# Four graph layers on one core: the attention layer's last unit and the column sums of the next weights stand one pair of steps later

**Trace summary.** The page is one execution under the profiler, slowest core; times in us unless marked ns, Lnnn a source line. Parts: engine busy times, 40 slices in busy tenths (PEclk is TensorE's granted clock), DMA queues, the critical chain, the costliest instruction groups (busy, mean ns, idle before and its releaser), DMA issues. The chain is left out here.

```text
span 893.9 us, 13952 instructions
## 1 busy us (share of the span) xinstructions
PE 859.6 (96%) x5260; PEld 534.4 (60%) x5260; DVE 586.4 (66%) x1566; ACT 465.3 (52%) x635; POOL 124.2 (14%) x275
## 2 busy tenths in 40 slices
PE   1999999999999999999999999999999999999996
PEld 1879888985445455545544554586455555575565
DVE  5678978879875767766776787676534344465434
ACT  2666566657886958868777788653100000000122
POOL 1000100102000131132022112121100000010222
PEclk9999999999999999999999999999999999999999
DMA  9998676311010000100100000000000000000011
GB/s 320 367 395 327 219 271 232 90 13 30 13 13 1 2 12 1 13 1 1 12 1 1 7 1 0 4 2 1 0 1 1 1 1 1 1 2 1 33 58 64
DMA packets 24205, 56.13 MB, mean 63 GB/s; under 512 B 7757, under 2 KB 17099, under 8 KB 21579
## 3 DMA queue, kind: packets, MB, share of 16 engines
q1 hardware_dynamic: 24138, 55.24, 18.9%
HBM read 51.81 MB, written 3.42 MB: 62 GB/s over the span
## 5 line engine op out<-in xcount | busy, mean ns | idle before, releaser
L925 PE MATMUL sum<-zone,xs 128*128 128x512 f16 (+1 forms) x1092 | 232.0, 364 | 0.6 <-DVE zt L1168 0.6
L818 PE MATMUL sum<-adj_t,xs 128*128 128x256 fp8e4 (+1 forms) x1688 | 227.9, 292 | 0.7 <-DVE adj_t L1229 0.7
L818 PEld LDWEIGHTS sum<-adj_t,xs 128*128 128x128 f16 x1688 | 164.4, 98 | 48.5 <-issue 1.0
L925 PEld LDWEIGHTS sum<-zone,xs 128*128 128x128 f16 x1092 | 106.7, 98 | 113.2 <-DVE zt L1168 1.1
L1395 DVE TENSOR_TENSOR zone<-zone 128x1024 f16<-128x1024 f32 (+1 forms) x91 | 104.3, 1147 | 96.5 <-ACT zone L549 96.5
L908 PE MATMUL sum<-adj_t,xs 128*128 128x512 fp8e4 (+1 forms) x728 | 158.9, 364 | 0.0
L549 ACT ACTIVATE zone<-zone 128x1024 f16<-128x1024 f32 (+1 forms) x91 | 90.1, 990 | 92.9 <-PE sum L925 84.2
L1385 DVE SCALAR_TENSOR_TENSOR zone<-zone,columns,adj_t 128x512 f32<-128x512 f32 (+1 forms) x182 | 120.9, 706 | 0.8 <-issue 0.7
L908 PEld LDWEIGHTS sum<-adj_t,xs 128*128 128x128 f16 x728 | 71.2, 98 | 74.0 <-ACT zt L626 0.2
L483 ACT ACTIVATE zone<-slb,columns 128x512 f32<-128x512 f32 (+1 forms) x182 | 114.5, 677 | 0.3
L388 POOL TENSOR_TENSOR little<-little 128x2 f32<-128x2 f32 x52 | 15.9, 306 | 613.7 <-DVE little L1241 362.0
(11 more groups left out here) (191 smaller groups left out, 860.4 us busy)
## 6 DMA issues: line engine op xcount, KB each, us to landing
zone<-in_adj_dram SPq DMA_DIRECT2D x19, 1663.5 KB, 7.8
adj_t<-in_adj_dram SPq DMA_DIRECT2D x4, 1536.0 KB, 12.9
out_dram<-x SPq DMA_DIRECT2D x6, 512.0 KB, 2.9
x<-in_x_dram SPq DMA_DIRECT2D x2, 1280.0 KB, 7.7
zone<-in_adj_dram SPq DMA_DIRECT2D x2, 832.0 KB, 8.6
zone<-in_adj_dram SPq DMA_DIRECT2D x2, 831.5 KB, 11.8
slb<-sl_rows SPq DMA_DIRECT2D x6, 256.0 KB, 4.6
zone<-in_adj_dram SPq DMA_DIRECT2D x1, 1455.6 KB, 8.5
```

What stands on the lines that cost most here:

```text
L818: ins = mm(bank[:, f, 0:width], parts[:, 2 * q + mi, part, f * P:(f + 1) * P], adj_t[:, 2 * q + mi, start:start + width], start=(is_first ...
L925: ins = mm(PA[:, f, 0:width], xs[:, 2 * q + mi, part, f * P:(f + 1) * P], wr[:, g % WRS, wpart, mi, 0:width], start=(q == 0 and mi == 0 an ...
```

**Starting point.**

| what | value |
|---|---|
| time, median of 3 (lowest to highest) | 896.34 us (896.17 to 898.19) |
| the profiled execution's own time | 895.94 us |
| its span in the profile | 893.9 us |
| TensorE busy (PE) | 859.6 us, 96% of the span |
| VectorE busy (DVE) | 586.4 us, 66% |
| ScalarE busy (ACT) | 465.3 us, 52% |
| GpSimd busy (POOL) | 124.2 us, 14% |
| mean granted TensorE clock | 0.998 |

**Task.**

```python
def _L1_gnn_ref(x, adj_a, adj_b, W_sa, a_sa, W_gcnb, b_gcnb, Wa, ba, Wb, bb):
    type_sum_a = adj_a @ x
    ...
    attn = e / (jnp.sum(e, axis=1, keepdims=True) + 1e-05)
    x_a = attn @ h
    x_b = adj_b @ (x @ W_gcnb) + b_gcnb
    return jax.nn.sigmoid(attn_a * x_a + attn_b * x_b)

def _L2_gnn_ref(input_features, adj, W, b):
    A = (adj != 0).astype(input_features.dtype)
    hidden = input_features @ W + b
    deg = jnp.sum(A, axis=0)
    return A @ hidden / deg[:, None]
...
    x = _layernorm(x + _L0_gnn_ref(x, adj, L0_gnn_W, L0_gnn_b), axis=-1)
    x = _layernorm(x + _L1_gnn_ref(x, adj, adj, L1_gnn_W_sa, ...), axis=-1)
    x = _layernorm(x + _L2_gnn_ref(x, adj, L2_gnn_W, L2_gnn_b), axis=-1)
    x = _layernorm(x + _L3_gnn_ref(x, adj, L3_gnn_W1, L3_gnn_b1, ...), axis=-1)
```

**Patch.** In the third layer's first chunk, TensorE issues the products of the attention layer's unit 25 in front of pair 1 (steps 3 and 4) and no longer in front of pair 0 (steps 1 and 2). It issues the column sums of the weights in front of pair 5 (steps 11 and 12) and no longer in front of pair 4 (steps 9 and 10). No instruction is added, removed or resized, and the order on the other engines is as it was.

```diff
             def layer2(c, cp, width):
                 if first(c):
                     pe.wait_ge(zt_ready, ZT2)
-                    spots = {0: lambda: attention_products(HALVES - 1), 4: weight_sums}
+                    spots = {1: lambda: attention_products(HALVES - 1), 5: weight_sums}
                 else:
```

**Estimate beforehand.** The prediction took TensorE to bound the kernel where the change acts. Removing its one wait of 1.36 us, with nothing given back, gave 896.34 - 1.36 = 894.98, forecast as 895.0 us in a range of 893.9 to 896.2.

**After the run.** New time over old: 0.9982, so close to no change.

The changed kernel takes 894.73 us (median of 17, 894.29 to 896.68), against 896.34 us before (median of 17 by now, 895.78 to 898.25). The ratio is 0.9982, with a 95% interval of 0.9976 to 0.9989: 1.6 us less, between 1.0 and 2.2 us.

A forecast was written before the change was run, and what follows sets the result against it.

The forecast's parts named there:

- The bound: TensorE bounds the kernel from 600 us to the end; its largest waits there are 1.4 and 0.5 us.
- The gain: Third layer's first chunk: TensorE's wait for VectorE's mix before the last unit's products goes, saving 1.36 us.
- The slack: VectorE's chain behind the moved products comes about 2 us later; about 4 and 3.6 us remain, so nothing is given back.
- The other side: VectorE's chain slips some 9 us; next chunk's first product waits, some 4 us net, about 900; slower by over 0.3%: 0.04.

**Why the prediction was right, and which term was too small.**

**The main cause.** Before the change, TensorE finished the first of the 13 steps of the third layer's first chunk and then stood still for 1.36 us, because the products of the attention layer's last unit write PSUM banks that VectorE was still reading, to mix the results of the unit before. This mix ended at 617.61 us and the products started at 617.76. TensorE takes its instructions in order, so the big products behind, which had all that they needed, stood still too. The change puts two such steps ahead of the waiting products. The mix then ends two microseconds before the products are due, the wait is gone, and the chunk takes 35.44 us where it took 37.03 us. That 1.59 us agrees with the measured gain: 896.34 to 894.73 us, ratio 0.9982 (0.9976 to 0.9989). With the products moved alone the chunk took the same 35.44 us; with the column sums of the weights moved alone it took 37.06 us, with the wait of 1.39 us still in it, and the kernel 896.15 us. The mix was the last condition but not the only late one: ScalarE's copy of a part of the products' inputs ended at 616.87, also behind the end of the first step at 616.40, and the two steps cover both.

**The order on TensorE.** The Trainium skill (TensorE: Matmul & The Clock Gate, Part 3: Packing small matmuls — row/col tiling, The mechanism) says that matmuls start and end strictly in program order. This case's trace agrees: in the kernel before, the second and third step came behind the waiting products, while in the changed kernel the second step started near 618.6 us (616.83 and a third of the 5.18 us that the three steps took), 1.4 us before the mix ended.

**The bound.** The prediction took TensorE as the bound where the change acts, since from 600 us to the end its largest waits were 1.4 and 0.5 us. That held: the chunk got shorter when the wait went, and the stretch behind it took 242.3 to 242.4 us in all six traces, so the gain was not given back there.

**The gain.** The prediction put it at the idle time in the trace, 1.36 us, for 895.0 us; 894.73 us was measured. The mechanism was right, and this term was too small by 0.23 us. The trace shows where the rest lies. A row of matmuls ends in the profile later than the next row can start: in the changed kernel the three steps run from 616.83 to 622.17, and the products behind start at 622.01, so 0.16 us overlap. Behind a wait this overlap is lost, since the idle time is counted from the end of the row. And the first four products took 1.11 us behind the wait and 1.04 us without it. 1.36 + 0.16 + 0.07 = 1.59 us. Two other kernels bear this out. With the column sums moved alone the idle time was 1.39 us, and the chunk was 1.62 us longer than in the changed kernel: 1.39 + 0.16 + 0.07. With the products two pairs of steps later than in the changed kernel, two new idle times of 2.67 and 0.51 us made it 3.51 us longer: 2.67 + 0.51 and twice 0.16 give 3.50.

**The slack.** VectorE turns the last unit's results into the last block of x, which TensorE needs for the chunk's last step; behind that it centres the weights and corrects the chunk's sums, which the next chunk's first product reads. The prediction had this chain slip by about 2 us and left 4 us of slack ahead of the last step and 3.6 us ahead of the next chunk's first product, so that nothing is given back. Counted from the chunk's start, VectorE first read the last unit's results at 8.94 us and not at 7.08, a slip of 1.86 us. The last block of x was ready at 637.78 and step 12 started near 641.9: 4.1 us. The correction of the sums ended at 648.72 and its reader started at 652.27: 3.55 us. From the first read of the last unit's results to the last block of x takes 12.0 us in the kernel before (621.59 to 633.60), in the changed one (625.77 to 637.78), and with the products one and two pairs later still the same. So the slack can be spent by hand: with the products one pair later it was 0.67 us and the time stayed at 894.54 us; with them two pairs later TensorE waited 2.67 us in front of the last step and 0.51 us in front of the next chunk's first product, and the kernel took 898.74 us.

**The other side.** The prediction named a chain that slips by 9 us as the way to a slower kernel, at about 900 us. In the changed kernel it slipped by 1.86 us. The kernel with the products two pairs later is the nearest to that case: its chain slipped by 8.8 us against the kernel before (the first read at 15.85 us from the chunk's start, against 7.08), and it was indeed slower, by 1.7 to 3.7 us. But the loss lay elsewhere and was smaller than the prediction put it: not some 4 us net from a wait in front of the next chunk's first product, but 2.67 us in front of the last step and 0.51 us in front of that product, which left the chunk 1.92 us longer than before the change.

**What to carry to other kernels.**

On an engine that is busy nearly all the time, look for the few waits left and put work that is ready ahead of the instruction that waits: here two steps of 1.73 us each hid a wait of 1.36 us. Before moving it, measure how long the chain behind the moved instruction is and who reads its end; that slack, here 4.1 us at the chosen place and 0.67 us one pair of steps later, says how far it may move: one pair further TensorE waited 2.67 us. When a wait goes, the gain is the idle time and the overlap of rows that the wait had broken, here 1.59 us for an idle time of 1.36 us.

**What the runs showed of the hardware that was not expected.**

The same instructions at the start of the kernel, which the change does not touch, took 2.3 us longer in the profiled execution of the changed kernel. Both traces show TensorE idle in front of the same transposes at about 35 us, for 1.40 us in the kernel before and for 2.36 us in the changed one. The timeline of the changed kernel there (start, length, engine, instruction, idle before):

```profile
36.00 0.38 PE L796 MATMUL quad<-idb,zone 128*128 128x128 bf16 x4 [2.36 <-issue]
36.22 1.49 PE L818 MATMUL sum<-adj_t,xs 128*128 128x256 fp8e4 x8
37.50 0.63 PE L796 MATMUL quad<-idb,zone 128*128 128x128 bf16 x4
37.92 1.91 PE L818 MATMUL sum<-adj_t,xs 128*128 128x256 fp8e4 x8
```

And busy times by stretch in the same trace (start:end, length, then PE, PEld, DVE, ACT and POOL busy with their counts, the granted clock, the DMA share and GB/s):

```profile
36.00:38.00 2.00, 2.00 (x17) 1.71 (x18) 0.00 (x0) 0.60 (x1) 0.00 (x0) 0.66 1.06 381
38.00:40.00 2.00, 2.00 (x14) 1.51 (x12) 0.53 (x1) 1.21 (x2) 0.00 (x0) 0.50 1.06 389
40.00:42.00 2.00, 2.00 (x23) 1.83 (x21) 1.14 (x3) 1.72 (x4) 0.00 (x0) 0.98 1.06 382
```

The same place in the kernel before:

```profile
35.35 0.38 PE L796 MATMUL quad<-idb,zone 128*128 128x128 bf16 x4 [1.40 <-issue]
35.57 1.04 PE L818 MATMUL sum<-adj_t,xs 128*128 128x256 fp8e4 x8
```

And its stretch of 38 to 40 us, with the columns of the busy times above:

```profile
38.00:40.00 2.00, 2.00 (x25) 1.84 (x23) 1.64 (x3) 1.92 (x5) 0.00 (x0) 1.00 1.05 384
```

Behind the longer idle time the granted clock fell to 0.50, the lower of TensorE's two levels (1.2 GHz), a step of eight products took 1.91 us where it takes 1.04 us, and by 42 us the clock was back. Of the 2.3 us, 0.65 us are the later start behind the idle time (36.00 against 35.35) and the rest is the slower products. In the five other traces the idle time there was 0.68 to 1.78 us, and the clock stayed at 1.00. The Trainium skill (TensorE: Matmul & The Clock Gate, Part 1: The HAM clock gate) says that a monitor halves the array's clock when the array has been idle; the 0.50 here agrees. That this is what makes the highest times of each kernel is not shown: only one such execution has a trace.
